# The last sixteen steps of an RNN take their inputs' part from the first sixteen, and twenty of its rows are turned back inside it

## Chip, cores, metric

One core of one Trainium2 chip. The metric is the time of one execution in microseconds (us) on the device; the kernel before was run three times.

## What is computed

Two layers on x, two batches of 2048 tokens with 256 features, all in float32:

```python
x = x + rnn(layernorm(x), Wi, bi, Wh, bh)
x = x + ffn(layernorm(x), Wq, Wk, Ws, Wd, Wv, Wo)

def rnn(x, ...):
    xi = einsum('btd,hd->bth', x, Wi) + bi
    h = tanh(xi[:, t] + h @ Wh.T + bh)          # for each t, from h = 0; all h are the output

def ffn(x, ...):
    q, k = x @ Wq, x @ Wk                        # 8 heads of 64
    gl_v, gl_o = x @ Ws, x @ Wd                  # 5 experts a head
    v = (top2(gl_v) * sigmoid(gl_v)) over x @ Wv # mixed per head
    attn = softmax(q k^T / 8) v
    out = (top2mask(gl_o) over attn) @ Wo
```

## The kernel before

**The RNN in chunks.** The tokens are cut into 128 chunks of L = 32 steps (64 a batch), one chunk on each column of the matmuls, so 32 steps advance all chunks at once. A chunk's start state is that of the chunk before it at its end. To have it, the kernel first runs the last WARM = 16 steps of every chunk from a state of zero (slots 16 to 31 of `h_t`), copies the states over by one chunk (`start_states`), and then runs all 32 steps (`sweep`). At the end the end states are compared with the start states that were used (`diff`, `worst`, `flag`); were one off by more than 2^-21, every engine would run the sweep again, 63 times, under `If(again == 1)`. All engines but GpSimd read the flag and branch on it.

**A step.** TensorE multiplies a step's 128 normalised tokens with Wi (`x_part`, L919) into the two banks of `z`, and adds the state times Wh (`h_part`, L930); ScalarE takes tanh of the two halves (L1173) into `h_t`. Each part is four matmuls; as float32 each shows as two instructions. `x_part` of a step is issued behind `h_part` of the one before. `z` has two pairs of banks, used in turn. The rows of `xn` reach TensorE's layout (`xn_t`) by transposes (`transposes1`, L899) that ScalarE (L1161) and VectorE (L670) copy out of PSUM; rows 16 to 31 come first (GROUPS).

**Turning back.** After the branch `back_to_rows` (L988, two transposes a row) turns the states of a step back into token rows; VectorE adds x (L730, into `x_sb`) and measures the former row (L733). AT_ONCE = 14 rows go in one go, the other 18 between the work of the token stage. GpSimd works mean and deviation out (`statistics` with `rsqrt`, L293 to L300 and L33 to L38, and L572 and L573), for the parts of rows in PARTS, every operation waiting for the one before; ScalarE normalises rows with them (`normalise`, L1199, from `x_sb` into `xn`). SP stores the rows of `x_sb` as x1 for the end of the kernel.

**Token stage.** For each of 16 pairs of rows TensorE transposes them (L899), multiplies with Wv, Ws, Wd (`token_products`, L997), projects the first queries and keys (L789), and finds the first maxima of the scores (L805, reduced by VectorE at L604). VectorE and GpSimd find the two largest gates meanwhile.

**Attention.** 32 units of 16 blocks, in an order that is written out in tables. Scores are seeded with minus their maximum, which is found one unit ahead; AHEAD lists at which steps a third maximum is issued beside the two of a block of two steps. This part runs from about 230 us to the end.

Each engine's queue is in program order, and all waits are semaphores set by hand.

## Time and profile before

| what | value |
|---|---|
| median of 3 runs | 1600.45 us (1600.16 to 1601.74) |
| the profiled execution's own time | 1601.67 us |
| its span in the profile | 1599.7 us |
| TensorE busy | 1525.1 us, 95% of the span |
| ScalarE, VectorE, GpSimd busy | 77%, 66%, 82% |
| the chain that ended last | TensorE 82%, ScalarE 10%, VectorE 4% |
| mean granted TensorE clock | 0.985 |

Busy matmul time counts pipelined instructions, so 95% says only that TensorE rarely rests. The table is over the whole span; the change touches only what lies before 270 us, and that stretch has to be read for itself, from the chain of waits and the timeline.

### The profile page before, as it was taken

The page shows a single profiled execution, that of the slowest core. Times are in us where ns is not written, and L with a number is a line of the kernel's source. Part 1 is how long each engine was busy: PE and PEld are TensorE (multiplying, and loading weights), DVE is VectorE, ACT ScalarE, POOL GpSimd, SP SyncE. Part 2 cuts the span into 40 slices and gives each one's busy share as a digit, 9 for nine tenths or more (in the row PEclk, how much of TensorE's full clock was granted, in tenths as well). Part 3 has the DMA queues.
Part 4 walks back from the last instruction along what each step waited for, and adds up shares of the span by engine and source line. Part 5 has one row for each costly group of instructions (what it writes and reads, how often), then busy time and mean ns, then how long its engine had stood idle before and what let it go on. Part 6 is the DMA issues. An engine that isn't in the chain of part 4 may idle for free.

```text
span 1599.7 us, 23763 instructions
## 1 busy us (share of the span) xinstructions
PE 1525.1 (95%) x7633; PEld 642.2 (40%) x7633; DVE 1054.3 (66%) x1385; ACT 1230.7 (77%) x1551; POOL 1316.6 (82%) x1208
## 2 busy tenths in 40 slices
PE   6989969999999999999999999999999999999997
PEld 5985433333333333333333333333333333333433
DVE  7106568777777777777777776667766677777532
ACT  3334627788888888888888888888888888888883
POOL 1006786889999999999999998888988989998766
PEclk9997969999999999999999999999999999999999
DMA  3005420101111111111111121111221111100112
GB/s 135 0 1 127 130 70 9 32 9 30 30 37 30 31 30 37 30 31 30 37 47 47 47 68 52 52 52 31 72 52 37 33 28 30 31 14 14 34 41 60
DMA packets 79686, 68.38 MB, mean 43 GB/s; under 512 B 34832, under 2 KB 74832, under 8 KB 79056
## 3 DMA queue, kind: packets, MB, share of 16 engines
q1 hardware_dynamic: 79568, 66.94, 15.0%
q8 instruction: 58, 0.95, 0.3%
q14 instruction: 60, 0.49, 0.2%
HBM read 50.55 MB, written 16.37 MB: 42 GB/s over the span
## 4 chain that ended last, share of the span: by engine, by line
PE 82%; ACT 10%; DVE 4%; issue 3%; POOL 1%; DMA 0%; ACTq 0%; DVEq 0%; POOLq 0%
PE av L838 28%; PE s_ps L826 19%; PE mx_ps L805 9%; ACT probs L1098 9%; PE s_ps L789 8%; PE s_ps L919 3%; PE s_ps L930 3%; PE s_ps L997 2%; PE s_ps L892 2%; PE s_ps L846 2%; PE s_ps L852 2%; DVE tops L604 1%; PE s_ps L878 1%; PE mx_ps L892 1%; DVE sum_ps L632 1%
## 5 line engine op out<-in xcount | busy, mean ns | idle before, releaser
L604 DVE TENSOR_REDUCE tops<-mx_ps 128x2 f32<-128x1024 f32 x512 | 625.5, 1222 | 344.6 <-PE mx_ps L805 341.4
L566 POOL TENSOR_TENSOR sum_hi<-sum_hi,probs 128x512 f32<-128x512 f32 x448 | 572.1, 1277 | 108.4 <-ACT probs L1098 95.6
L1098 ACT ACTIVATE probs<-s_ps 128x1024 f32<-128x1024 f32 x512 | 497.2, 1022 | 165.5 <-PE s_ps L826 107.4
L1126 ACT ACTIVATE s_ps<-shift_t 128x1024 f32<-128x1024 f32 x510 | 515.2, 1024 | 45.1 <-DVE y L653 21.1
L826 PE MATMUL s_ps<-q_s,k_s 64*128 64x512 f32 x2048 | 490.2, 597 | 1.7 <-ACT s_ps L1126 1.3
L838 PE MATMUL av<-probs,v_sb 128*64 128x512 f32 x2048 | 490.9, 600 | 0.0
L805 PE MATMUL mx_ps<-k_hi,q_hi 64*128 64x512 f32 x1024 | 293.4, 569 | 19.3 <-DVE tops L604 17.1
L632 DVE TENSOR_TENSOR sum_ps<-probs,sum_ps 128x512 f32<-128x512 f32 x416 | 287.3, 691 | 34.8 <-ACT probs L1098 15.2
L826 PEld LDWEIGHTS s_ps<-q_s,k_s 64*128 64x128 f32 x2048 | 180.2, 185 | 156.1 <-ACT s_ps L1126 109.6
L805 PEld LDWEIGHTS mx_ps<-k_hi,q_hi 64*128 64x128 f32 x1024 | 96.0, 184 | 340.3 <-DVE tops L604 229.8
L838 PEld LDWEIGHTS av<-probs,v_sb 128*64 128x64 f32 x2048 | 132.5, 136 | 249.0 <-issue 232.0
L510 POOL TENSOR_TENSOR mixed_v<-xv_c,gates 128x640 f32<-128x640 f32 x128 | 158.9, 1263 | 10.6 <-DVE gates L724 7.7
L540 POOL TENSOR_TENSOR mixed_o<-o_rows,chosen 128x640 f32<-128x640 f32 x128 | 158.4, 1258 | 8.9 <-ACT o_rows L1150 4.0
L293 POOL TENSOR_TENSOR sm<-st 128x8 f32<-128x8 f32 (+1 forms) x5 | 1.0, 207 | 119.2 <-DVE st L733 118.9
L517 POOL TENSOR_TENSOR mixed_v<-mixed_v 128x512 f32<-128x512 f32 x64 | 82.7, 1292 | 0.5
L1173 ACT ACTIVATE h_t<-s_ps,bias 128x128 f32 (+1 forms) x96 | 30.1, 363 | 57.6 <-PE s_ps L930 56.6
L551 POOL TENSOR_TENSOR acc<-acc,mixed_o 128x640 f32<-128x640 f32 x48 | 74.3, 1548 | 0.2
L546 POOL TENSOR_TENSOR acc<-acc,mixed_o 128x640 f32<-128x640 f32 x48 | 74.0, 1542 | 0.2
L789 PE MATMUL s_ps<-xn_t,w_odd 128*64 128x512 f32 x256 | 63.6, 618 | 2.9
L789 PE MATMUL s_ps<-xn_t,w_even 128*64 128x512 f32 x256 | 61.3, 604 | 2.3
L523 POOL TENSOR_TENSOR v_sb<-mixed_v 128x256 f32<-128x256 f32 x64 | 51.3, 801 | 4.2
L919 PE MATMUL s_ps<-xn_t,wi_sb 128*128 (+1 forms) x384 | 50.7, 275 | 1.7 <-DVE xn_t L670 0.9
(120 smaller groups left out, 1155.4 us busy)
## 6 DMA issues: line engine op xcount, KB each, us to landing
xv_c<-xv_dram SPq DMA_DIRECT2D x64, 320.0 KB, 3.1
shift_t<-shift_dram SPq DMA_DIRECT2D x29, 512.0 KB, 5.2
xv_dram<-tok_sb SPq DMA_DIRECT2D x32, 160.0 KB, 1.8
x_sb<-x SPq DMA_DIRECT2D x4, 1024.0 KB, 7.4
x_dram<-x_sb SPq DMA_DIRECT2D x8, 512.0 KB, 5.9
x<-x_dram SPq DMA_DIRECT2D x32, 128.0 KB, 2.3
out<-y SPq DMA_DIRECT2D x64, 64.0 KB, 2.1
acc_dram<-acc SPq DMA_DIRECT2D x4, 640.0 KB, 3.5
```

What stands on the lines that cost most here:

```text
L510: linked(e.tensor_tensor(mixed_v[:, j], xv_c[t % 3][:, j].unsqueeze(1).to_broadcast([P, 2, E, DH]), gates[:, p // PAIRS, 2 * n + j, p % PA ...
L540: linked(e.tensor_tensor(mixed_o[:, j], o_rows[:, 2 * batch + j].unsqueeze(2).to_broadcast([P, 2, E, DH]), chosen[:, 2 * batch + j].unsque ...
L566: e.tensor_tensor(a, a0, x, ALU.add).then_inc(hi_added, 1)
L604: v.tensor_reduce(tops[:, u % 2, i, c, :], mx_ps[:], AX.X, ALU.max).then_inc(mx_free, 1)
L632: v.tensor_tensor(to[:], x, former, ALU.add).then_inc(lo_added, 1)
L789: ins = mm(bank_of(key)[half, :], w_pair[p % 2][:, k, 0 if what == "k" else 1, half], tokens[:, k, :], start=(k == 0), stop=(k == DC - 1))
L805: ins = mm(mx_ps[:, h, :], q_hi[u % SLOTS][HALVES[h], i * P:(i + 1) * P], k_hi[p % 2][HALVES[h], c * CH:(c + 1) * CH], start=True, stop=True)
L826: mm(s_ps[2 * pair_of(g) + h], k_s[p % 2][HALVES[h], j * P:(j + 1) * P], q_s[u % SLOTS][HALVES[h], :], start=False, stop=True, skip_group_ ...
L838: ins = mm(av[HALVES[h], :], v_sb[p % 2][:, j, h, :], probs[g % PBUF][:, h, :], start=(j == 0), stop=(j == UNIT - 1))
L919: last = nc.tensor.matmul(z[q % 2][m][:, 0:P], wi_sb[:, k, m * P:(m + 1) * P], xn_t[:, k, s, :], start=(k == 0), stop=alone and k == DC - 1)
L1098: a(probs[g % PBUF][:], s_pair[pair_of(g)][:], ACT.Exp, scale=SCALE).then_inc(exp_done, 2)
L1126: a(s_pair[pair_of(g)][:], shift_t[u % 2][:].bitcast(F32), ACT.Copy).then_inc(seed_in, 1)
```

## The change

- The inputs' part of the 16 warm steps is copied by ScalarE from `z` into `xn_t`, over the rows that it came from (`keep_inputs`). `z` gets a third pair of banks (`av`, `sum_ps`), and in the warm steps `x_part` runs two steps ahead instead of one. Loops there are written out.
- In steps 16 to 31 of the sweep there is no `x_part`: VectorE copies the kept part into `z` (`seed_inputs`), TensorE waits for that (`seeded`) and adds the state's part.
- Behind `h_part` of each of these steps TensorE turns one row back (rows 0 to 15); VectorE adds and measures it. Row 16 is turned before the transpose of `worst`, rows 17 to 19 behind it, ahead of the branch. AT_ONCE is 20.
- VectorE works out the statistics of rows 0 to 7 in two pieces, in steps 26 and 28 (`statistics`, `deviations`). GpSimd does the other three parts, after the branch (`cleared`).
- Sums go to `xn` and normalised rows to `x_sb`, the other way round from before. The stores of x1 and the load of the second pair's weights wait for `cleared`. ScalarE waits for the x1 stores before the first exponential instead of the second.
- If the sweep is repeated, the twenty rows are made again.
- AHEAD: one maximum moves from the first block of the attention to its fifth.

```diff
-AT_ONCE = 14
+AT_ONCE = 20
-AHEAD = (0, 2, 16, 18, 20, 22, 32, 34)
+AHEAD = (2, 8, 16, 18, 20, 22, 32, 34)
-        z = [[s_ps[0], s_ps[1]], [s_ps[2], s_ps[3]]]
+        z = [[s_ps[0], s_ps[1]], [s_ps[2], s_ps[3]], [av, sum_ps]]
-        PARTS = [(0, 4), (4, 8), (8, 16), (16, 24), (24, L)]
+        PARTS = [(0, 8), (8, 16), (16, 24), (24, L)]
...
                 def load_weights(p):
                     if p == 1:
-                        sp.wait_ge(back, 1)
+                        sp.wait_ge(cleared, 1)
...
                 def store_rows1(g):
+                    sp.wait_ge(cleared, 1)
                     sp.wait_ge(added, (g + 1) * G)
...
                 pool.wait_ge(ranks_set, E)
-                for n, (lo, hi) in enumerate(PARTS):
+                pool.wait_ge(cleared, 1)
+                for lo, hi in PARTS[1:]:
                     pool.wait_ge(measured, hi)
...
+                def seed_inputs(s, steps):
+                    eng.wait_ge(h_ready, 2 * (steps - 1))
+                    v.tensor_copy(s_pair[s % 2][:, :, 0:P], xn_t[:, :, s, :]).then_inc(seeded, 1)
+
+                def add_row(s):
+                    eng.wait_ge(back, s + 1)
+                    v.tensor_tensor(xn[:, s, :], tp[s % 2][:, 0:D], x_sb[:, s, :], ALU.add).then_inc(added, 1)
+                    if s:
+                        measure(s - 1)
...
                 start_states(WARM)
+                seed_inputs(WARM, WARM + WARM)
+                lo, hi = PARTS[0]
+                for s in range(WARM, L):
+                    if s < L - 1:
+                        seed_inputs(s + 1, WARM + s + 1)
+                    add_row(s - WARM)
+                    if s == WARM + 10:
+                        eng.wait_ge(measured, hi)
+                        statistics(v, link, lo, hi - lo)
+                    elif s == WARM + 12:
+                        deviations(v, link, lo, hi - lo)
+                        v.scalar_tensor_tensor(less[:, lo:hi], mean[:, lo:hi], -1.0, rstd[:, lo:hi], ALU.mult, ALU.mult
+                                               ).then_inc(norm2_known, 1)
...
+                add_row(16)
                 eng.wait_ge(worst_turned, 1)
...
+                for s in range(17, AT_ONCE):
+                    add_row(s)
                 eng.wait_ge(flagged, 1)
                 again = v.value_load(flag[0:1, 0:1], min_val=0, max_val=1)
...
+                eng.sem_inc(cleared, 1)
...
-                sweep(WARM)
+                with pe.Fori(0, WARM // 2 - 1) as i:
+                    h_part(0, i * 2 + WARM, i * 2)
+                    x_part(1, i * 2 + 1)
+                    h_part(1, i * 2 + (WARM + 1), i * 2 + 1)
+                    x_part(0, i * 2 + 2)
+                h_part(0, 2 * WARM - 2, WARM - 2)
+                x_part(1, WARM - 1)
+                h_part(1, 2 * WARM - 1, WARM - 1)
+                for s in range(WARM, L):
+                    pe.wait_ge(seeded, s - WARM + 1)
+                    h_part(s % 2, WARM + s, s)
+                    back_to_rows(s - WARM)
+                back_to_rows(16)
                 pe.wait_ge(mismatch, 1)
                 nc.tensor.transpose(tk[0][0:1, 0:P], worst[:], ident[:]).then_inc(worst_turned, 1)
+                for s in range(17, AT_ONCE):
+                    back_to_rows(s)
                 pe.wait_ge(flagged, 1)
...
+                def keep_inputs(w):
+                    if w:
+                        act.wait_ge(xi_done, w)
+                    else:
+                        act.wait_ge(z_ready, DC)
+                    for m in range(DC):
+                        a(xn_t[:, m, L - WARM + w, :], z[w % 3][m][:, 0:P], ACT.Copy).then_inc(xi_kept, 1)
+
+                keep_inputs(0)
+                for w in range(WARM):
+                    step(w % 3, w, L - WARM + w + 1)
+                    for n in (1, 2) if w == 0 else (w + 2,):
+                        if n < WARM:
+                            keep_inputs(n)
```

How the instructions move. On TensorE, before, the end of the sweep: the last three parts, the transpose of `worst`, and the flag, with what each waits for:

```order
L930 MATMUL s_ps<-h_t,wh_sb 128x128 [waits h_ready]
L930 MATMUL s_ps<-h_t,wh_sb 128x128
L930 MATMUL s_ps<-h_t,wh_sb 128x128 [waits h_ready]
L930 MATMUL s_ps<-h_t,wh_sb 128x128
L919 MATMUL s_ps<-xn_t,wi_sb 128x128 x4
L930 MATMUL s_ps<-h_t,wh_sb 128x128 [waits h_ready]
L930 MATMUL s_ps<-h_t,wh_sb 128x128
L930 MATMUL s_ps<-h_t,wh_sb 128x128 [waits h_ready]
L930 MATMUL s_ps<-h_t,wh_sb 128x128
L970 MATMUL av<-ident,worst 1x128 [waits mismatch]
L972 TENSOR_LOAD flag [waits flagged]
L972 ISA x2
```

Now, at the 17th step of the sweep and the next (L984 is `h_part`, L993 is `back_to_rows`):

```order
L984 MATMUL s_ps<-h_t,wh_sb 128x128
L984 MATMUL s_ps<-h_t,wh_sb 128x128 [waits h_ready,seeded]
L984 MATMUL s_ps<-h_t,wh_sb 128x128
L984 MATMUL s_ps<-h_t,wh_sb 128x128 [waits h_ready]
L984 MATMUL s_ps<-h_t,wh_sb 128x128
L993 MATMUL mx_ps<-ident,h_t 128x128 x2
L984 MATMUL s_ps<-h_t,wh_sb 128x128 [waits h_ready,seeded]
L984 MATMUL s_ps<-h_t,wh_sb 128x128
L984 MATMUL s_ps<-h_t,wh_sb 128x128 [waits h_ready]
L984 MATMUL s_ps<-h_t,wh_sb 128x128
```

The inputs' part (the row with `x4` before) is gone, the wait for the seed stands beside that for the state, and two transposes stand between the parts.

On VectorE, before, from the copies of the start states to the flag, nothing stood between them for the whole sweep:

```order
L678 COPY h_t<-h_t 128x2x63 [waits h_ready]
L678 COPY h_t<-h_t 128x2x63
L687 TENSOR_TENSOR diff<-h_t 128x126 [waits h_ready]
L687 TENSOR_TENSOR diff<-h_t 128x126 [waits dve_chain]
L691 TENSOR_REDUCE worst<-diff 128x1 [waits dve_chain]
L694 TENSOR_REDUCE worst_all<-av 1x1 [waits worst_turned]
L695 TENSOR_SCALAR flag<-worst_all 1x1 [waits dve_chain]
```

Now, in the middle of the sweep (L694 copies the kept inputs into `z`, L698 adds a row, L704 measures one, L301 and L302 are the last two of the eight statistics that stand between them):

```order
L300 TENSOR_SCALAR sm<-sm 128x8 [waits dve_chain]
L301 TENSOR_SCALAR sm<-sm 128x8 [waits dve_chain]
L302 TENSOR_TENSOR sm<-sm 128x8 [waits dve_chain]
L694 COPY s_ps<-xn_t 128x2x128 [waits h_ready,dve_chain]
L698 TENSOR_TENSOR xn<-mx_ps,x_sb 128x256 [waits back]
L704 BN_STATS st<-xn 128x6 [waits added]
L694 COPY s_ps<-xn_t 128x2x128 [waits h_ready]
L698 TENSOR_TENSOR xn<-mx_ps,x_sb 128x256 [waits back]
```

The copy for the next step stands ahead of the addition of this step's row; behind the statistics stands the copy for step 28.

## Rows read from the trace of the kernel before

**Rows 1.** The page, busy tenths in forty slices of 40 us: TensorE's granted clock.

```profile
PEclk9997969999999999999999999999999999999999
```

**Rows 2.** Chain of waits, 100 to 142 us: start, duration, what (us).

```profile
116.07 4.68 issue
...
131.43 1.10 ACT xn L1199 x2
...
132.57 1.12 PE av L899 x4
...
138.82 0.44 PE mx_ps L988 x4
```

**Rows 3.** Timeline, two RNN steps: start, duration, engine, line [idle before, releaser].

```profile
61.71 0.62 ACT L1173 ACTIVATE h_t<-s_ps,bias 128x128 f32 x2 [1.17 <-PE s_ps L930]
62.41 0.97 PEld L930 LDWEIGHTS s_ps<-h_t,wh_sb 128*128 128x128 f32 x8
...
63.49 0.37 ACT L1173 ACTIVATE h_t<-s_ps,bias 128x128 f32 x1 [1.16 <-PE s_ps L930]
```

**Rows 4.** Timeline, last L930, the flag, first instruction after the branch.

```profile
112.44 0.97 PEld L930 LDWEIGHTS s_ps<-h_t,wh_sb 128*128 128x128 f32 x8
...
115.92 0.14 DVE L695 TENSOR_SCALAR flag<-worst_all 1x1 int32<-1x1 f32 x1
120.72 0.71 PEld L988 LDWEIGHTS mx_ps<-ident,h_t 128*128 128x128 f32 x4 [5.34 <-issue]
```

**Rows 5.** Timeline, VectorE's additions of turned rows.

```profile
121.51 0.78 DVE L730 TENSOR_TENSOR x_sb<-mx_ps,x_sb 128x256 f32<-128x256 f32 x2 [5.45 <-PE mx_ps L988]
...
123.39 0.41 DVE L730 TENSOR_TENSOR x_sb<-mx_ps,x_sb 128x256 f32<-128x256 f32 x1
...
124.05 0.41 DVE L730 TENSOR_TENSOR x_sb<-mx_ps,x_sb 128x256 f32<-128x256 f32 x1
```

**Rows 6.** Timeline, GpSimd, first of 23 operations on four rows' statistics.

```profile
124.95 0.20 POOL L293 TENSOR_TENSOR sm<-st 128x4 f32<-128x4 f32 x1 [118.86 <-DVE st L733]
```

**Rows 7.** Stretch: busy us of PE, PEld, DVE, ACT, POOL; clock; DMA share.

```profile
138.00:193.00 55.00, 53.98 (x223) 27.85 (x221) 29.96 (x49) 38.71 (x129) 40.04 (x95) 1.00 0.54 148
```

**Rows 8.** Timeline, token stage: a turned pair of rows and its first addition.

```profile
138.66 0.60 PE L988 MATMUL mx_ps<-ident,h_t 128*128 128x128 f32 x4
...
139.08 0.42 DVE L730 TENSOR_TENSOR x_sb<-mx_ps,x_sb 128x256 f32<-128x256 f32 x1 [0.37 <-PE mx_ps L988]
```

**Rows 9.** Timeline, transposes of the first sixteen rows, and what follows them.

```profile
17.66 0.60 ACT L1161 ACTIVATE xn_t<-mx_ps 128x512 f32<-128x512 f32 x1 [0.26 <-PE mx_ps L899]
...
18.38 1.86 PEld L919 LDWEIGHTS s_ps<-xn_t,wi_sb 128*128 128x128 f32 x16 [1.15 <-issue]
...
30.88 0.91 PEld L899 LDWEIGHTS mx_ps<-ident,xn 128*128 128x128 f32 x8
...
34.48 0.97 PEld L930 LDWEIGHTS s_ps<-h_t,wh_sb 128*128 128x128 f32 x8 [1.23 <-issue]
```

**Rows 10.** Timeline, VectorE: two linked operations, a copy of 512 columns.

```profile
20.58 0.17 DVE L37 TENSOR_SCALAR sm<-sm 128x8 f32<-128x8 f32 x1
20.79 0.17 DVE L38 TENSOR_TENSOR sm<-sm 128x8 f32<-128x8 f32 x1
...
50.84 0.69 DVE L670 COPY xn_t<-mx_ps 128x512 f32<-128x512 f32 x1 [6.32 <-PE mx_ps L899]
```

**Rows 11.** Timeline, first blocks of the attention.

```profile
243.72 1.23 DVE L604 TENSOR_REDUCE tops<-mx_ps 128x2 f32<-128x1024 f32 x1 [2.65 <-PE mx_ps L805]
...
245.00 0.50 PE L805 MATMUL mx_ps<-k_hi,q_hi 64*128 64x512 f32 x2 [1.32 <-DVE tops L604]
```

**Rows 12.** Stretches as in rows 7: transposes alone, the flag, the branch.

```profile
50.00:56.00 6.00, 4.48 (x32) 3.08 (x30) 2.72 (x5) 2.79 (x6) 0.00 (x0) 1.00 0.00 0
113.70:116.50 2.80, 0.27 (x1) 0.08 (x1) 1.42 (x5) 0.45 (x2) 0.00 (x0) 1.00 0.00 0
116.50:120.70 4.20, 0.00 (x0) 0.00 (x0) 0.00 (x0) 0.00 (x0) 0.00 (x0) 0.52 0.02 6
```

More of the change, by code:

```diff
@@ L727, in _ @@
                 eng.wait_ge(ranks_set, E)
-                for s in range(L):
-                    eng.wait_ge(back, s + 1)
-                    v.tensor_tensor(x_sb[:, s, :], tp[s % 2][:, 0:D], x_sb[:, s, :], ALU.add).then_inc(added, 1)
-                    if s:
-                        eng.wait_ge(added, s)
-                        v.bn_stats(st[:, s - 1, :], x_sb[:, s - 1, :]).then_inc(measured, 1)
-                eng.wait_ge(added, L)
-                v.bn_stats(st[:, L - 1, :], x_sb[:, L - 1, :]).then_inc(measured, 1)
+                for s in range(AT_ONCE, L):
+                    add_row(s)
+                measure(L - 1)
                 compare(0)
@@ L894, in project_rows, with transpose_pair @@
                     ins.then_inc(rows_done, 1)
-                def transpose_pair(n, j, normed, done):
+                def transpose_pair(n, j, rows, normed, done):
                     for s2 in range(2):
@@ L912, in transposes1, with x_part, h_part @@
                             pe.wait_ge(tp1_dve, (n - 2 * GJ) // 2)
-                        transpose_pair(n, PAIR_ORDER[n], tp, tp1)
-                def x_part(q, s, alone=False):
+                        transpose_pair(n, PAIR_ORDER[n], xn, tp, tp1)
+                def x_part(q, s, first=False, kept=False):
                     for m in range(DC):
                         for k in range(DC):
-                            last = nc.tensor.matmul(z[q % 2][m][:, 0:P], wi_sb[:, k, m * P:(m + 1) * P],
-                                                    xn_t[:, k, s, :], start=(k == 0),
-                                                    stop=alone and k == DC - 1)
-                        if alone:
+                            last = mm(z[q][m][:, 0:P], wi_sb[:, k, m * P:(m + 1) * P], xn_t[:, k, s, :],
+                                      start=(k == 0), stop=(k == DC - 1))
+                        if first:
                             last.then_inc(z_ready, 1)
-                def h_part(parity, steps, slot):
+                    if kept and not first:
+                        last.then_inc(xi_done, 1)
+                def h_part(q, steps, slot):
                     for k in range(DC):
@@ L929, in h_part @@
                         for m in range(DC):
-                            last = nc.tensor.matmul(z[parity][m][:, 0:P], wh_sb[:, k, m * P:(m + 1) * P],
-                                                    h_t[:, k, slot, :], start=False, stop=(k == DC - 1))
+                            last = mm(z[q][m][:, 0:P], wh_sb[:, k, m * P:(m + 1) * P], h_t[:, k, slot, :],
+                                      start=False, stop=(k == DC - 1), skip_group_check=True)
                             if k == DC - 1:
@@ L990, in back_to_rows @@
                     last.then_inc(back, 1)
+                pe.wait_ge(ident_ok, 1)
+                transposes1(0, GJ)
+                pe.wait_ge(cell_in, 64)
+                pe.wait_ge(tp1_act, GJ)
+                for w in range(WARM + 1):
+                    if w:
+                        pe.wait_ge(xi_kept, DC * w)
+                    if w >= 2:
+                        h_part((w - 1) % 3, w - 1, L - WARM + w - 1)
+                    for n in (0, 1) if w == 0 else (w + 1,):
+                        if n == 2 * GJ:
+                            pe.wait_ge(tp1_act, 2 * GJ)
+                        if n < WARM:
+                            x_part(n % 3, L - WARM + n, first=(n == 0), kept=True)
+                    if w == 6:
+                        transposes1(GJ, 2 * GJ)
@@ new lines, in _ @@
+                pe.wait_ge(flagged, 1)
+                again = nc.tensor.value_load(flag[0:1, 0:1], min_val=0, max_val=1)
+                with pe.If(again == 1):
+                    pe.wait_ge(added, AT_ONCE)
+                    with pe.Fori(0, C - 1) as r:
+                        x_part(0, 0)
+                        pe.wait_ge(started, r * DC + 2 * DC)
+                        for s in range(L):
+                            h_part(s % 2, r * L + (WARM + L + s), s)
+                            if s < WARM - 1:
+                                x_part((s + 1) % 2, s + 1)
+                            elif s < L - 1:
+                                pe.wait_ge(seeded, r * WARM + (WARM + s + 2 - WARM))
+                    pe.wait_ge(h_ready, 2 * (WARM + C * L))
+                    for s in range(AT_ONCE):
+                        if s >= 2:
+                            pe.wait_ge(added_again, s - 1)
+                        for k in range(DC):
+                            last = nc.tensor.transpose(tp[s % 2][:, k * P:(k + 1) * P], h_t[:, k, s + 1, :], ident[:])
+                        last.then_inc(back_again, 1)
+                    pe.wait_ge(added_again, AT_ONCE)
@@ L992, in token_products @@
+                pe.wait_ge(w_tok_in, 16)
                 def token_products(t):
@@ L999, in token_products @@
                     last.then_inc(tok, 1)
-                pe.wait_ge(h_ready, 2 * (WARM + L))
-                for s in range(AT_ONCE):
-                    back_to_rows(s)
                 for j in range(JT):
```

116 lines of the change are left out of this document (50 added, 66 removed).

## Prediction

> **What bounds the kernel now.** I read the busy tenths by slice first [rows 1]: TensorE is at nine tenths nearly everywhere, and its granted clock sags in two of the first slices, so the first 250 us hold what is not matmul-bound. The chain of waits there [rows 2] shows an RNN of 48 steps. A step is eight L919 instructions (inputs' part) and eight L930 (states' part), 0.89 us each, without a gap: TensorE paces it at 1.79 us. Then nothing runs on TensorE from 116.07 to 120.75 ("issue"), and the next pieces that matter are a normalised row at 131.43 and its transpose at 132.57. The timeline of one step [rows 3] gives the slack: both tanhs of a step take 0.62 us from 61.71 and are done at 62.33, the first of them at about 62.08; the next L930 starts at 62.41 because L919 fills TensorE to then, and 1.08 us later, at 63.49, the next tanh starts.
>
> The timeline behind the last step [rows 4]: last L930 at 112.44, flag at 115.92 (written 116.06), next TensorE instruction at 120.72, 4.66 us later: reading the flag and the branch. Then fourteen rows are turned back, added and measured at 0.66 us each [rows 5], and GpSimd, from four rows' statistics, needs a chain of 23 small operations from 124.95 on [rows 6] before the first normalised row can start at 131.43. So 16.5 us lie between the flag and the first transpose of the token stage. That stage is bound by TensorE: 53.98 of 55.00 us busy [rows 7].
>
> **The change, term by term.**
>
> *After the flag: gains 10.5 us.* Twenty rows and the statistics of eight are ready before the branch, so ScalarE may normalise at once after it. What ScalarE needs between flag and first work is not shown, since it waited for the statistics; it lies between nothing and the 15.4 us to 131.43. TensorE's 4.66 us is the same flag, load and branch, and VectorE's first work comes 5.45 us after the flag, also an upper bound [rows 4, 5]. I take 4.66. Two rows are normalised in 1.10 us, TensorE follows 0.04 us later [rows 2]: 5.8 instead of 16.5, a gain of 10.7. The flag itself moves by the net of the next four terms, -3.8 + 3.5 + 0.55 + 0 = +0.25 us: 10.5 remain. VectorE adds rows 17 to 19 first (2 us), so its signal that the branch is over (cleared) comes some 6.5 us after the flag, and GpSimd's 23 operations for rows 8 to 15 at 0.28 us [rows 6] end 13 us after the flag; row 8 is wanted some 17 us after it (5.8, and three pairs of rows at some 3.7 us each, the stage's 55 us over 15 pairs). Covered. On SP's queue the stores of x1 and the load of w_odd now wait for cleared too; what reads them comes in the attention, and the token stores behind them wait for token products that are later still. ScalarE's wait for the x1 stores moves up by one exponential, to the end of the token stage, far behind them.
>
> *The last sixteen steps: saves 3.8 us.* Without L919 a step is bound by its loop: 1.08 us to the first tanh, 0.37 for it [rows 3], and the way back to TensorE: a copy that ends at 18.26 frees TensorE at 18.38, 0.12 us, a normalised row in 0.04 [rows 9, 2]; I take 0.10. That makes 1.55 us, 0.24 less, sixteen times. The turned row costs TensorE 0.22 us (four instructions in 0.44, two a row [rows 2]); 0.89 and 0.22 fit under 1.55. VectorE per step: a copy of 256 columns, between a row's addition (0.41) and the 512-column copy (0.69), taken at 0.42, an addition and a measurement at 0.33 each [rows 5, 10]: 1.1 of 1.55. The row is ready 1.31 us after the step's start (0.42 from TensorE's start on a row to VectorE's [rows 8]), so VectorE is through 0.46 us into the next step, and the seed for the step after stands at 0.94, with 0.61 us to spare.
>
> *Statistics in VectorE's queue: costs 3.5 us.* Linked operations on 8 columns follow each other at 0.205 us [rows 10]. Eight of them after step 26 are 1.65 us, fourteen after step 28 are 2.87. Queued behind them is the seed of the next step but one, and TensorE waits for that: less the spare time, 1.13 and 2.33 us. The second is a pause of TensorE of 2.8 us.
>
> *End of the RNN: costs 0.55.* The last row's addition and measurement stand ahead of the differences (0.25), another pair ahead of the maximum over the turned column (0.3).
>
> *The first sixteen steps: nothing, of three parts.* ScalarE now also copies the inputs' part. The copies start 0.4 us into the next step (0.89 + 1.08 + 0.22 - 1.79, by the timing in [rows 3]) and end before its tanh at 1.08, so TensorE stays the pace. At the start TensorE waits for copies (0.35), and the last step has no L919 before it (1.55 for 0.89: 0.66). Against that stands the stop for eight rows' transposes, now 3.6 us from 30.88 to 34.48, where TensorE waits for ScalarE's fourth copy [rows 9]; the next L930 no longer needs it: -1.0.
>
> *Token stage: saves 1.3.* Six of its 18 turned rows leave it, 0.22 us each [rows 2].
>
> *The maxima moved from the first to the fifth block of attention: saves 0.7.* VectorE is on the chain there, a maximum is 1.23 us, and TensorE waits 1.32 us for one [rows 11]. The bounds are 1.2 gained and as much lost (if it is late where it is put); the next scores also wait for a bank that ScalarE must have seeded, which takes a part of it.
>
> Sum: -10.5 - 1.3 - 0.7 = -12.5 (the RNN's terms are in the 10.5). Against the profiled execution's 1601.67 that is 1589.2; the median stands 1.2 us lower, so **1588.0**.
>
> **The clock, and a rule.** The rows show full clock while TensorE had 4.5 us of 6 busy with transposes alone (50 to 56 us), and half clock, 1.2 for 2.4 GHz, from some 2.8 us with 0.27 busy on [rows 12]. The new steps hold matmuls, transposes and a short pause each, like the first of these stretches, so I expect full clock; the pause of 2.8 us in step 29 resembles the second and can lose it, which would cost the two steps left 0.67 us each. At the start of the token stage half clock is paid now (four transposes take 1.12 us at 132.57 and 0.44 at 138.82 [rows 2]) and will be again, since TensorE rests some 4.5 us before it; not paying it would give 2.4, half of the 5 us or so between these two rows.
> The Trainium skill (TensorE: Matmul & The Clock Gate, Part 4: PE-mode transpose) says that transposes do not count like matmuls as activity for the clock. By that rule the new steps would be filled with nothing that counts, and the sum would be about 1599 instead of 1588; this trace speaks against it, with the clock at 1.00 through six microseconds of transposes.
>
> **Rivals.**
> 1. *Half clock through the last sixteen steps.* Six instructions stand ahead of the first tanh, each 0.11 us longer at half clock: 0.67 a step, 10.7 in all, **1598.8**, no difference. For it: each step now holds a pause, and transposes in place of matmuls. Against: 50 to 56 us [rows 12]. Chance 0.07.
> 2. *ScalarE's way past the branch is longer*, or code loading stalls the new, unrolled steps. Each microsecond costs one; 3 to 5 give **1591 to 1593**. For it: the 4.66 us is TensorE's, not its own, and TensorE itself now enters the branch later, behind rows 17 to 19. Chance 0.15.
> 3. *The stage behind follows differently.* From 195 to 230 us VectorE and TensorE hand maxima to each other, partly at half clock, and where the clock falls may move; 2 to 4 us either way, **1584 to 1592**. Chance 0.08.
> 4. *VectorE becomes the pace, and the kernel slower.* If the seed of a step had to wait for the row turned in the step before it, the loop would be 0.89 + 0.42 + 0.33 + 0.42 + 0.42 + 0.06 = 2.5 us, 1.0 more than 1.55: +15.8, **1603.8**. It decides from 2.33 us a step on. Against: in VectorE's order the seed stands ahead of the row's addition, so the loop closes over two steps. Chance 0.04.
> That the twenty rows are not hidden at all would be rival 4 in another form: VectorE's work for them sets the pace.
>
> **Numbers.** Forecast 0.66, its own range 1585 to 1591: the way back to TensorE at 0.05 or 0.2 (-0.8 to +1.6), the clock (-2.4 to +1.4), the maxima (-0.5 to +1.9). To hold 8 in 10 the range takes in rival 2 and most of 3: 1584.5 to 1594.5; rivals 1 and 4 and the far ends of 2 are left out. A measurement can tell 0.2%, 3.2 us, from no change. Faster by more: forecast, rivals 2 and 3 and a little of 1, 0.91. Within: 0.05. Slower: 0.04.
>
> **What would show it.** Right: L930 to L930 at 1.55 us from the 17th step of the sweep; TensorE's waits for the seed near 1.1 and 2.3 us, and nowhere else; flag within 1 us of 116; first transpose of normalised rows near 122; the same groups of matmuls from there on some 12 us earlier. Wrong: steps above 1.8 us or granted clock 0.5 in them, a first normalised row much behind 121, or a token stage that ends less than 11 us earlier.

## The result and the profile after

| | before | changed |
|---|---|---|
| median of 7 runs | 1601.58 us (1600.06 to 1602.45) | 1594.97 us (1592.30 to 1595.99) |
| ratio, 95% interval | | 0.9959 [0.9948, 0.9971] |
| the profiled execution: own time, span | 1601.67, 1599.7 us | 1594.88, 1592.7 us |

The changed kernel is faster by 6.6 us; the forecast was 12.5 for the profiled execution and a time of 1588.0, with a range from 1584.5 to 1594.5. The seven runs before include the three from above. A second set of runs of the same changed kernel, below, gave 0.9951 [0.9937, 0.9965]. About half of the expected gain did not arrive, and the profile shows where.

The RNN's second half, timeline of the changed kernel (start, duration, engine, line [idle before, releaser]; L984 is the states' part, L993 a turned row, L1236 the tanh, L694 VectorE's copy of the kept inputs, L732 the flag, L1271 ScalarE's normalised rows, L953 their first transposes):

```profile
18.20 3.76 PE L973 MATMUL s_ps<-xn_t,wi_sb 128*128 128x128 f32 x16 [0.78 <-ACT xn_t L1225]
...
84.75 0.97 PEld L984 LDWEIGHTS s_ps<-h_t,wh_sb 128*128 128x128 f32 x8
...
87.39 0.63 ACT L1236 ACTIVATE h_t<-s_ps,bias 128x128 f32 x2 [0.93 <-PE s_ps L984]
87.88 0.97 PEld L984 LDWEIGHTS s_ps<-h_t,wh_sb 128*128 128x128 f32 x8 [0.42 <-issue]
...
106.12 1.16 PE L984 MATMUL s_ps<-h_t,wh_sb 128*128 128x128 f32 x8 [1.26 <-DVE s_ps L694]
...
111.38 2.07 PE L984 MATMUL s_ps<-h_t,wh_sb 128*128 128x128 f32 x8 [2.32 <-DVE s_ps L694]
113.68 2.05 PE L984 MATMUL s_ps<-h_t,wh_sb 128*128 128x128 f32 x8
...
118.79 0.14 DVE L732 TENSOR_SCALAR flag<-worst_all 1x1 int32<-1x1 f32 x1
120.22 2.07 ACT L1271 ACTIVATE x_sb<-xn,sm 128x256 f32<-128x256 f32 x4 [4.00 <-issue]
124.10 1.09 PE L953 MATMUL av<-ident,x_sb 128*128 128x128 f32 x4 [4.10 <-issue]
```

From 86.32 to 103.48 the L984 groups follow each other at 1.56 us (87.88 and 89.44 are two of them), against 1.79 before. TensorE waits twice for VectorE, and the two L984 groups after the second wait take 2.07 and 2.05 us instead of 1.13 to 1.16. The flag is written at 118.93 (before 116.06), and TensorE's first L953 comes 5.17 us later (before 16.5).

Stretches of the same execution (from:to, length, busy us and instructions of PE, PEld, DVE, ACT, POOL, then granted clock, DMA share, GB/s):

```profile
86.00:106.00 20.00, 16.17 (x120) 13.67 (x120) 13.34 (x42) 7.98 (x26) 0.00 (x0) 1.00 0.00 1
109.00:110.50 1.50, 0.06 (x1) 0.00 (x0) 1.26 (x8) 0.38 (x2) 0.00 (x0) 1.00 0.00 0
110.50:111.00 0.50, 0.00 (x0) 0.00 (x0) 0.43 (x4) 0.00 (x0) 0.00 (x0) 0.63 0.00 0
111.00:127.50 16.50, 10.35 (x42) 8.24 (x43) 8.46 (x27) 5.18 (x12) 4.15 (x21) 0.50 0.27 59
```

The clock is full through the new steps, falls to 1.2 GHz inside the second wait, and is back only at about 127.7, in the token stage.

The stages behind, same view (L843 a projection, L859 a maximum's products, L880 the scores, L892 the weighted values). The rows stand at the start of the projections, at the first and third maximum, and in the block of the attention that now holds a third maximum:

```profile
139.24 3.65 PE L843 MATMUL s_ps<-xn_t,w_even 128*64 128x512 f32 x16
147.49 0.50 PE L859 MATMUL mx_ps<-k_hi,q_hi 64*128 64x512 f32 x2
...
156.02 0.50 PE L859 MATMUL mx_ps<-k_hi,q_hi 64*128 64x512 f32 x2 [0.58 <-DVE tops L611]
...
251.46 1.88 PE L880 MATMUL s_ps<-q_s,k_s 64*128 64x512 f32 x8
253.57 0.49 PE L859 MATMUL mx_ps<-k_hi,q_hi 64*128 64x512 f32 x2 [0.24 <-DVE tops L611]
256.10 0.50 PE L859 MATMUL mx_ps<-k_hi,q_hi 64*128 64x512 f32 x2 [2.03 <-DVE tops L611]
256.54 2.87 PE L892 MATMUL av<-probs,v_sb 128*64 128x512 f32 x8
259.33 0.79 PE L859 MATMUL mx_ps<-k_hi,q_hi 64*128 64x512 f32 x2
259.93 2.32 PE L880 MATMUL s_ps<-q_s,k_s 64*128 64x512 f32 x8
```

The same groups in the kernel before, in the same order (L789 a projection, L805 a maximum's products, L826 the scores):

```profile
149.41 3.65 PE L789 MATMUL s_ps<-xn_t,w_even 128*64 128x512 f32 x16
...
165.17 0.49 PE L805 MATMUL mx_ps<-k_hi,q_hi 64*128 64x512 f32 x2
...
261.67 1.88 PE L826 MATMUL s_ps<-q_s,k_s 64*128 64x512 f32 x8
...
267.82 1.88 PE L826 MATMUL s_ps<-q_s,k_s 64*128 64x512 f32 x8
```

Together they give the ledger, changed minus before: first transpose of the token stage 124.10 against 132.57, -8.5; first projection 139.24 against 149.41, -10.2; third maximum 156.02 against 165.17, -9.15; the scores before the changed block 251.46 against 261.67, -10.2; the scores behind it 259.93 against 267.82, -7.9, and -7.5 two blocks on; the end -7.0. So the flag comes 2.9 us late; the part behind it and the token stage gain as forecast; 1 us is lost at the first maxima and 2.7 us around the fifth block.

### The profile page after: what moved, and what is told of

Same layout as the page of the kernel before. It is cut to its first block, busy times and chain, and to the rows that moved or that the text cites. A ratio compares the mean times of both kernels' runs of the same rounds, so it can differ in the third digit from the quotient of the medians.

```text
span 1592.7 us, 23315 instructions
## 1 busy us (share of the span) xinstructions
PE 1515.7 (95%) x7505; PEld 631.4 (40%) x7505; DVE 1067.1 (67%) x1423; ACT 1238.3 (78%) x1583; POOL 1308.5 (82%) x1162
## 4 chain that ended last, share of the span: by engine, by line
PE 68%; ACT 9%; issue 4%; DVE 2%; POOL 1%; ACTq 0%; DVEq 0%
PE av L892 27%; PE s_ps L880 18%; ACT probs L1162 9%; PE mx_ps L859 8%; PE s_ps L843 7%; PE s_ps L946 2%; PE s_ps L900 2%; PE s_ps L906 2%; PE s_ps L932 1%; POOL sum_hi L571 1%; DVE tops L611 1%; DVE sum_ps L639 1%; PE mx_ps L946 1%; POOL mixed_o L545 0%; ACT s_ps L1190 0%
## 5 line engine op out<-in xcount | busy, mean ns | idle before, releaser
L880 PE MATMUL s_ps<-q_s,k_s 64*128 64x512 f32 x2048 | 491.8, 598 | 2.7 <-ACT s_ps L1190 2.3
L892 PE MATMUL av<-probs,v_sb 128*64 128x512 f32 x2048 | 491.9, 601 | 0.0
L859 PE MATMUL mx_ps<-k_hi,q_hi 64*128 64x512 f32 x1024 | 294.8, 572 | 19.4 <-DVE tops L611 18.2
L880 PEld LDWEIGHTS s_ps<-q_s,k_s 64*128 64x128 f32 x2048 | 180.4, 186 | 158.8 <-ACT s_ps L1190 112.3
L892 PEld LDWEIGHTS av<-probs,v_sb 128*64 128x64 f32 x2048 | 132.7, 136 | 249.9 <-issue 231.3
L859 PEld LDWEIGHTS mx_ps<-k_hi,q_hi 64*128 64x128 f32 x1024 | 96.1, 184 | 339.4 <-DVE tops L611 228.1
L843 PE MATMUL s_ps<-xn_t,w_odd 128*64 128x512 f32 x256 | 63.6, 618 | 3.0 <-ACT probs L1162 0.4
L843 PE MATMUL s_ps<-xn_t,w_even 128*64 128x512 f32 x256 | 61.3, 604 | 2.5 <-ACT probs L1162 0.4
L1236 ACT ACTIVATE h_t<-s_ps,bias 128x128 f32 (+1 forms) x86 | 27.2, 364 | 42.5 <-PE s_ps L984 42.4
L984 PE MATMUL s_ps<-h_t,wh_sb 128*128 128x128 f32 (+1 forms) x336 | 47.5, 286 | 6.9 <-DVE s_ps L694 3.6
```

The lines of the kernel that those rows point to most:

```text
L843: ins = mm(bank_of(key)[half, :], w_pair[p % 2][:, k, 0 if what == "k" else 1, half], tokens[:, k, :], start=(k == 0), stop=(k == DC - 1))
L859: ins = mm(mx_ps[:, h, :], q_hi[u % SLOTS][HALVES[h], i * P:(i + 1) * P], k_hi[p % 2][HALVES[h], c * CH:(c + 1) * CH], start=True, stop=True)
L880: mm(s_ps[2 * pair_of(g) + h], k_s[p % 2][HALVES[h], j * P:(j + 1) * P], q_s[u % SLOTS][HALVES[h], :], start=False, stop=True, skip_group_ ...
L892: ins = mm(av[HALVES[h], :], v_sb[p % 2][:, j, h, :], probs[g % PBUF][:, h, :], start=(j == 0), stop=(j == UNIT - 1))
```

## The experiments

All twelve start from the changed kernel. Ratios are to the kernel before on the same chip (0.9959 for the changed kernel); where only spans are given, the kernel was run once.

**1. The maxima back at their rows.**

```diff
-AHEAD = (2, 8, 16, 18, 20, 22, 32, 34)
+AHEAD = (0, 2, 16, 18, 20, 22, 32, 34)
```

> The changed kernel with its eight maxima at their old rows (0, 2, 16, ...), the rest as changed. Theory (from the trace of the changed kernel): in the fifth block of the attention TensorE waits 2.0 us for VectorE at the third maximum, loses its clock until about 3 us later, and 2.75 us are gone there, while the first block gains 0.75; with the old rows the time is 2.0 us lower, about 1593.0, there is no fall of the clock near 258 us of the span, and the stretch from the first product of block 1 to that of block 6 is about 2 us shorter. Rival (the prediction on record): the moved maximum is worth 0.7 us, and the time is 1595.7. Second rival: the fall of the clock there is chance or comes with the shift by 10 us, so that it stays with the old rows too; then the time is 1595.7 as well.

Measured: 1588.81 us, 0.9928 [0.9915, 0.9941]. The block, timeline:

```profile
248.10 1.88 PE L880 MATMUL s_ps<-q_s,k_s 64*128 64x512 f32 x8
...
252.75 0.50 PE L859 MATMUL mx_ps<-k_hi,q_hi 64*128 64x512 f32 x2 [0.17 <-DVE tops L611]
253.09 1.88 PE L880 MATMUL s_ps<-q_s,k_s 64*128 64x512 f32 x8
```

The block takes 4.99 us (248.10 to 253.09) instead of 8.47 (251.46 to 259.93), with no wait of 2 us. The clock does not fall, as stretches of the changed kernel and then of this one show:

```profile
257.00:260.00 3.00, 3.00 (x12) 0.96 (x10) 0.87 (x1) 0.00 (x0) 1.57 (x2) 0.57 0.15 19
```

```profile
247.00:257.00 10.00, 9.42 (x44) 3.08 (x40) 9.16 (x11) 7.66 (x9) 9.89 (x10) 1.00 0.06 10
```

Both rivals fall. The moved maximum costs 3.5 us there and gives 0.7 in the first block. The 5 us between the two medians are more than these 2.8; the profile of this run started the RNN faster, on which more under 9.

**2. The statistics of rows 0 to 7 on GpSimd.** GpSimd's loop now covers all four parts and waits for cleared ahead of the second; VectorE keeps only its copies, additions and measurements.

```diff
-                    if s == WARM + 10:
-                        eng.wait_ge(measured, hi)
-                        statistics(v, link, lo, hi - lo)
-                    elif s == WARM + 12:
-                        deviations(v, link, lo, hi - lo)
...
-                pool.wait_ge(cleared, 1)
-                for lo, hi in PARTS[1:]:
+                for lo, hi in PARTS:
+                    if lo == PARTS[1][0]:
+                        pool.wait_ge(cleared, 1)
```

> The changed kernel with the statistics of rows 0 to 7 on GpSimd while the RNN runs (23 operations of 0.28 us, 6.6 us from about 104 us of the span on), not on VectorE. Theory: both waits of TensorE for the next step's inputs (1.3 and 2.3 us) go, the clock stays at 1.00 to the RNN's last step, so that the last two steps take 1.56 us and not 2.27; the last product comes 5.0 to 5.3 us earlier (from 113.65 to about 108.5), the flag 5.3 to 5.8 us earlier, and the time falls by about 5.5 us to 1589.5. Rival 1: the clock falls at the RNN's end whatever stands before it; only the waits go, and the time falls by 3.6 us to 1591.4. Rival 2: GpSimd's small operations hold up VectorE's copies and the steps come out longer than 1.56 us; the gain is then under 3 us.

Measured: 1587.59 us, 0.9920 [0.9907, 0.9934]. Timeline (the code is five lines shorter there: L979 is L984, L948 is L953):

```profile
106.47 1.13 PE L979 MATMUL s_ps<-h_t,wh_sb 128*128 128x128 f32 x8 [0.21 <-ACT h_t L1231]
108.03 1.13 PE L979 MATMUL s_ps<-h_t,wh_sb 128*128 128x128 f32 x8 [0.21 <-ACT h_t L1231]
...
112.01 0.14 DVE L726 TENSOR_SCALAR flag<-worst_all 1x1 int32<-1x1 f32 x1
...
117.06 1.09 PE L948 MATMUL av<-ident,x_sb 128*128 128x128 f32 x4 [4.08 <-issue]
```

TensorE waits for no seed, the granted clock is 1.00 from 86 to 112 us, and no step is over 1.56 us: the theory holds and both rivals fall. The flag, at 112.15, is 6.8 us earlier than in the changed kernel's profile; 1.8 of that is a faster start of the RNN, 5.0 the statistics.

**3. The second wait filled.**

```diff
+                    for _ in range({28: 10, 30: 18}.get(s, 0)):
+                        nc.tensor.transpose(sum_ps[:, 0:P], ident[:], ident[:])
                     pe.wait_ge(seeded, s - WARM + 1)
```

> The changed kernel with 10 and 18 transposes of the identity, whose result nothing reads, on TensorE ahead of the two waits for VectorE's statistics (1.2 and 2.2 us of work at 0.12 us each). The waits themselves stay. Theory: the clock falls because TensorE stands still in the second wait; with transposes in it the clock stays at 1.00, the last two steps take 1.56 and not 2.27 us, the flag comes 1.4 to 2.3 us earlier, and the time falls by 1.4 to 2.3 us to about 1593. Rival (transposes do not count as activity for the clock): the clock falls as before, and the time stays at 1595. Second rival: the transposes end after the inputs have come; the last steps begin later by some tenths of a us.

Measured: 1592.09 us, 0.9945 [0.9933, 0.9958]. Stretches, the eighteen transposes and what follows up to the flag, and the two last steps:

```profile
108.80:111.00 2.20, 2.15 (x20) 1.91 (x18) 1.86 (x12) 0.51 (x2) 0.00 (x0) 1.00 0.00 0
111.00:117.00 6.00, 3.71 (x27) 2.95 (x27) 4.61 (x16) 1.25 (x4) 0.00 (x0) 1.00 0.00 0
```

```profile
111.31 1.16 PE L984 MATMUL s_ps<-h_t,wh_sb 128*128 128x128 f32 x8 [0.36 <-DVE s_ps L694]
112.91 1.13 PE L984 MATMUL s_ps<-h_t,wh_sb 128*128 128x128 f32 x8 [0.21 <-ACT h_t L1238]
```

The products behind the wait start as late as before (111.31 against 111.38), but the clock stays at 1.00 and the flag comes 1.9 us earlier (117.03), from an equally slow start. So of the 5.0 us that the statistics cost, about 3.1 are the waits and 1.9 the clock that the second of them loses. By the Trainium skill (TensorE: Matmul & The Clock Gate, Part 4: PE-mode transpose) transposes do not count as busy in the same way as other work for the clock. Here 2.1 us of nothing else kept it up, and the measurement decides.

**4 and 5. TensorE's branch with a short body.** The fourth leaves out TensorE's repetition but for its first wait; the fifth leaves out 24 of the 32 steps in it, so that its body has 108 products and transposes instead of 232.

```diff
                 with pe.If(again == 1):
                     pe.wait_ge(added, AT_ONCE)
-                    with pe.Fori(0, C - 1) as r:
...
-                    pe.wait_ge(added_again, AT_ONCE)
```

```diff
-                        for s in range(L):
+                        for s in range(8):
```

> The changed kernel without the repetition of the RNN on TensorE (the body of its branch is one wait; the branch is not taken with these inputs). Leaves out TensorE's share of a repetition. Theory: TensorE's way from the flag to its first transpose of the next stage (5.1 us, of which 4.5 idle with nothing waited for) is spent behind the branch, in the jump over the long body; with a short body it takes about 1.5 us as on ScalarE (1.3), the first transpose comes 2.5 to 3.5 us earlier (the first two normalised rows are ready 2.4 us after the flag), and the time falls by about 2.7 us to 1592.3. Rival: reading the flag into a register is itself slow on TensorE; the gap stays over 4 us and the time at 1595.

> The changed kernel with 8 of the 32 steps in TensorE's repetition (leaves out the other 24 of a repetition, which isn't taken with these inputs); the body is then 108 instead of 232 products and transposes, before it was 256. Measures flag to TensorE's first transpose of the next stage: 4.9 to 5.2 us with the whole body, 2.5 with one wait in its place (there it already waits for ScalarE's rows). Theory A (a fixed price once the code behind the branch isn't there): 4.5 to 5.2 us, as with the whole body. Rival (the price grows with the length jumped over): 2.5 to 3.7 us.

Measured: the fourth 1590.45 us, 0.9932 [0.9918, 0.9945]; the fifth a span of 1589.4. Timelines, first of the fourth, then of the fifth:

```profile
115.84 0.14 DVE L732 TENSOR_SCALAR flag<-worst_all 1x1 int32<-1x1 f32 x1
...
117.26 2.08 ACT L1254 ACTIVATE x_sb<-xn,sm 128x256 f32<-128x256 f32 x4 [3.73 <-issue]
...
118.49 0.63 PE L953 MATMUL av<-ident,x_sb 128*128 128x128 f32 x4 [1.69 <-ACT x_sb L1254]
```

```profile
116.63 0.14 DVE L732 TENSOR_SCALAR flag<-worst_all 1x1 int32<-1x1 f32 x1
...
121.84 1.08 PE L953 MATMUL av<-ident,x_sb 128*128 128x128 f32 x4 [4.25 <-issue]
```

With the body gone TensorE starts 2.5 us behind the flag (115.98 to 118.49), and it is ScalarE's rows that it waits for (the medians are 4.3 us apart by their ratios, the starts 2.65: the rest is not explained, see under 9). With a body of half the length it is 5.07 us, as with the whole (5.17). Experiment 4 refutes its rival, that reading the flag is what is slow; experiment 5 refutes the one that the price grows with the length. The price is that of getting past a body somewhere above a single wait in length, and from 108 to 232 products and transposes it is the same. The Trainium skill (Advanced Engine Details and Errata, Control Flow Timing) has some 0.11 us for a compare-and-branch; the trace has far more here. The same page's ISA Cache section gives a cache of 32 KB, on TensorE of 128 KB, with only two lines, of 256 instructions each. That the code behind a long body has to be loaded after the branch is an inference from this; a fixed price would fit it, but no run here shows the loading itself, nor from which length on it would begin.

**7. A long body on ScalarE.**

```diff
                     act.wait_ge(redone, 1)
+                    for _ in range(1200):
+                        a(ident_r[:], ident[:], ACT.Copy)
```

> The changed kernel with 1200 copies of the identity onto itself behind ScalarE's repetition, in its branch, which isn't taken. Leaves nothing out. Theory (the price is that of the jump over a long body, on whichever engine): ScalarE's first normalised row starts 4 to 5 us after the flag instead of 1.29, and the stage behind starts later by 0.5 to 1.5 us. Rival (TensorE is the slow one, its body only adds to it): ScalarE stays at 1.3 us.

Measured: span 1588.0 us. ScalarE's row is

```profile
119.99 2.07 ACT L1273 ACTIVATE x_sb<-xn,sm 128x256 f32<-128x256 f32 x4 [5.85 <-issue]
```

With the flag at 116.59 that is 3.40 us behind it, against 1.29: 2.1 us more, where 2.7 to 3.7 were expected. A long body costs on ScalarE too, but less than on TensorE, and why is open. TensorE's start did not move (4.96 us behind the flag), though the last it now waits for is ScalarE.

**8. GpSimd holds its rank counting until all comparisons are there.**

```diff
-                        pool.wait_ge(compared, (E - 1) * n + d)
+                        pool.wait_ge(compared, (E - 1) * (n + 1))
```

> The changed kernel with GpSimd waiting for all of VectorE's comparisons of a part before it counts ranks, not for each. Theory (the two engines hold each other up on the tiles' memory): VectorE's three longer comparisons after the first maximum take 0.36 to 0.44 us again, not 1.0 to 1.5, and the second and third maximum come 0.3 and 1.0 us sooner against the first (from 151.61 - 147.49 = 4.12 to 3.8, and from 8.53 to 7.5). Rival: the comparisons are slow for another reason (the token columns just written), and they stay over 1 us. The time itself moves by less than the runs can tell.

Measured: span 1587.6 us. VectorE's comparisons, before, changed, and with the ranks held (timelines, one fence each):

```profile
157.77 0.44 DVE L711 TENSOR_TENSOR wh_sb<-logit 128x256 f32<-128x256 f32 x1
158.13 0.39 DVE L711 TENSOR_TENSOR above<-logit 128x128 f32<-128x128 f32 x1
```

```profile
147.58 1.49 DVE L770 TENSOR_TENSOR wh_sb<-logit 128x256 f32<-128x256 f32 x1
148.99 1.43 DVE L770 TENSOR_TENSOR above<-logit 128x128 f32<-128x128 f32 x1
```

```profile
148.03 0.45 DVE L770 TENSOR_TENSOR wh_sb<-logit 128x256 f32<-128x256 f32 x1
148.39 0.38 DVE L770 TENSOR_TENSOR above<-logit 128x128 f32<-128x128 f32 x1
```

The third maximum comes 7.50 us behind the first (155.43 - 147.93), not 8.53: the theory's numbers. In the kernel before, GpSimd's statistics ran until 158.3 and held its first counting back to 158.54, behind VectorE's comparisons; in the changed kernel they end at 142.5, the counting starts at 147.29, and the two engines meet. The Trainium skill (SBUF — State Buffer, Who interferes with whom) says that these two share a port that one of them holds exclusively for a whole instruction; the trace agrees, with 1.49 us for a comparison of 0.44.

**9. The changed kernel once more**, no edit.

> The changed kernel as it is, once more. Says how far one execution of it stands from another. Theory: the same waits at the same places, 1.26 us and 2.3 us in the RNN's second half, 2.0 us in the fifth block; what differs is where the clock is back after a wait, so that spans differ by 1 to 3 us with every wait alike; the median is 0.996 of the kernel before. If the profile's first 16 products of the RNN take 2.0 us instead of 3.8, the flag comes 1.8 us or more before 118.9. Rival: other waits in it, or a median more than 3 us from 0.996.

Measured: 1593.17 us, 0.9951 [0.9937, 0.9965]; span 1591.5, the same waits (1.26 and 2.33 us), flag at 119.24. The first products of the RNN are what differs between profiles: in this one and in five others of the fourteen 16 products take some 3.75 us, in the other eight, the kernel before among them, 2.02 us:

```profile
18.41 2.02 PE L919 MATMUL s_ps<-xn_t,wi_sb 128*128 128x128 f32 x16 [0.78 <-ACT xn_t L1161]
```

The transposes ahead of them take 3.5 to 3.8 us for 16 in all of them, twice their later time, so by these durations the clock rises either just before the products or just behind them, which is 1.8 us. (The profile's own row reads 1.00 there in both cases, so this rests on the durations alone.) Kernels whose instructions are the same up to this point are found on both sides, which speaks for chance; but no kernel was seen with both, and the changed one was slow in both its profiles. In experiments 1 and 4, which started fast, the medians gained 2.2 and 1.6 us more than the traces behind the start explain, which would fit a start that belongs to the kernel; experiment 12 started slowly and is the fastest of all, which would not. Whether the 1.8 us are part of the changed kernel's median is open. In its profile they are.

**10. Seventeen rows before the branch.**

```diff
-AT_ONCE = 20
+AT_ONCE = 17
```

> The changed kernel with 17 rows turned back before the branch instead of 20 (the last three go back into the stage behind). Forecast's price of a row: 0.22 us, so the stage from its first transpose to the first product of the projections is 0.66 us longer at the same clock; 15.14 us in the changed kernel (124.10 to 139.24) become 15.8. Rival: the rows lie beside waits there too, and the stage stays at 15.1; or VectorE's three additions, gone from behind the flag, let the stage start earlier and win it back.

Measured: span 1590.1 us; the stage takes 16.64 us (121.67 to 138.31). Its clock was half for 5.44 us of that, in the changed kernel for 3.6:

```profile
121.67:127.11 5.44, 5.28 (x21) 4.35 (x22) 3.41 (x11) 2.29 (x6) 2.27 (x12) 0.50 0.94 205
127.11:138.31 11.20, 11.20 (x55) 7.31 (x53) 7.48 (x22) 6.67 (x26) 5.13 (x25) 1.00 0.85 215
```

Four executions with twenty rows tell what this costs: 15.14, 15.33, 15.82 and 16.03 us with 3.6, 4.1, 5.1 and 5.5 us at half clock, so 0.5 us for each, and 13.3 for none. By that 16.64 is 13.9 at the full clock: the three rows cost 0.6 to 0.7 us, as forecast (0.66). The kernel before, with 16.84 and 4.55, comes to 14.6, so the six rows gave 1.2 to 1.3 of the 1.3 forecast. TensorE came 5.04 us behind the flag, so VectorE's three additions are no part of its way. Both rivals fall.

**11. The statistics late on VectorE**: the sums behind the inputs of the last step, the deviations behind the flag.

```diff
-                    if s == WARM + 10:
+                    if s == L - 2:
...
                 v.tensor_scalar(flag[:], worst_all[:], TOLERANCE, None, ALU.is_gt).then_inc(flagged, 1)
+                deviations(v, link, lo, hi - lo)
```

> The changed kernel with VectorE's two pieces moved to where nobody waits for it: the sums (1.6 us) behind the inputs of the RNN's last step, the deviations (2.6 us) behind the flag, ahead of rows 17 to 19. Theory: TensorE's waits of 1.26 and 2.3 us and the fall of the clock go; the last product comes as with GpSimd's statistics (about 108.0 where the RNN started at the full clock, 109.8 where at half), the flag at 112.2 to 112.7; ScalarE's first normalised row comes 2.4 to 2.8 us after the flag instead of 1.3, which costs nothing, since TensorE comes 4.9 us behind the flag anyway. The time is that of the statistics on GpSimd, ratio 0.992, about 1587.6. Rival 1: the sums delay row 15 and the difference, the flag comes 1 us later and the ratio is 0.9926. Rival 2: rows 17 to 19 come late and hold TensorE before the branch by 2.6 us; ratio 0.9935.

Measured: 1592.74 us, 0.9947 [0.9934, 0.9961]. The waits went, but both rivals came true, and the time of the theory did not. Timeline:

```profile
110.28 1.13 PE L983 MATMUL s_ps<-h_t,wh_sb 128*128 128x128 f32 x8 [0.21 <-ACT h_t L1235]
...
115.00 0.14 DVE L728 TENSOR_SCALAR flag<-worst_all 1x1 int32<-1x1 f32 x1
...
118.24 0.69 PE L992 MATMUL mx_ps<-ident,h_t 128*128 128x128 f32 x2 [3.29 <-DVE xn L698]
123.02 1.09 PE L952 MATMUL av<-ident,x_sb 128*128 128x128 f32 x4 [4.09 <-issue]
```

No step waits, but the flag (115.14) is 1.0 us later than in experiment 12 (114.11, from an equally slow start; 0.3 of it stood already at the last step), and row 19 waits 3.29 us for VectorE's addition of row 17, behind the deviations. TensorE enters the branch only after that row, and pays its way past the body from there: 123.02 against 119.34.

**6 and 12. The parts together**: the old maxima and GpSimd's statistics; and, in 12, the held ranks as well. The edits are those of 1, 2 and 8.

> The changed kernel with the maxima at their old rows and the statistics of rows 0 to 7 on GpSimd during the RNN, the two together. Theory: the two act in different stages and add up: 6.1 us under the changed kernel for the statistics and 2.0 to 2.7 us for the maxima, ratio to the kernel before about 0.9905, or some 1585.0 us with the kernel before at 1600.3. Rival: the fifth block's loss comes back by another wait (VectorE is 1.1 us late where GpSimd's work meets its gates), and the time stays at 1587.5.

> The changed kernel with the maxima at their old rows, the statistics of rows 0 to 7 on GpSimd, and GpSimd holding its rank counting until all comparisons of a part are there. Theory: the third maximum comes 1.0 us earlier than without the last of the three, as measured alone (7.50 instead of 8.53 us behind the first); the ratio to the kernel before falls from 0.9893 by 0.0006 to 0.9887, which the runs can hardly tell. Rival: what the held ranks delay (the gates of the fifth block) gives it back.

Measured: 1584.38 us, 0.9893 [0.9876, 0.9909], and 1581.65 us, 0.9879 [0.9864, 0.9894]. The first adds up as expected (1585.0 us, 0.9905). The second is the fastest of all, 20 us under the kernel before and 13 under the changed one; its distance to the first, 0.0014, is more than the theory's 0.0006 and less than the intervals can tell.

## Why the prediction was wrong

It is faster, as forecast, but by half as much, and 0.5 us outside the range. Two steps of the prediction failed, the statistics in VectorE's queue and the moved maximum. Taken from the two profiles, span against span (-7.0 for -12.5), by the prediction's own steps:

- *After the flag*, forecast -10.7, measured -11.3 (16.5 to 5.17). The sum held, its reason did not. ScalarE is past the branch after 1.29 us, not 4.66, and has rows ready; TensorE's own way past its branch is what ends last, as experiment 4 shows. The prediction had TensorE start 0.04 us behind ScalarE's rows, and so looked at the wrong engine. Rival 2, built on ScalarE, did not come.
- *The last sixteen steps*, forecast 1.55 us and -3.8, measured 1.56 and -3.6. Rival 1, half clock through them, is refuted by 1.00 from 86 to 106 us, and with it the time of 1599 by the rule of the Trainium skill; rival 4 as well.
- *Statistics in VectorE's queue*, forecast +3.5, measured about +5.0: **the step that failed first.** The waits came nearly as computed: the two steps that hold them are 1.08 and 2.14 us longer than 1.56 (106.12 against 103.48, 111.38 against 107.68), for 1.13 and 2.33. (With its own spare time of 0.61 us the sum should have read 1.04 and 2.26.) But the prediction wrote that the pause "can lose" the clock and took nothing for it in the sum, only up to +1.4 in its range, though its own row 12 showed a pause of 2.8 us followed by half clock. It did lose it, and that cost 1.9 us (experiment 3).
- *End of the RNN*, forecast +0.55, measured +0.6 (4.12 us from the last L979 to the flag in experiment 2, 3.51 before).
- *The first sixteen steps*, forecast 0, measured -0.9 where the start is equally fast (last L984 before the new steps at 82.96 in experiment 1, its counterpart before at 83.84), and +0.9 in the changed kernel's profile with its slow start. The 1.8 us between the two belong to no step of the forecast; they are the slow start of the RNN, and whether that is chance is open (experiment 9).
- *Token stage*, forecast -1.3, measured -1.2 for the rows, and -0.5 for a shorter stretch at half clock. Experiment 10 confirms the price of a row, 0.22 us.
- *The maxima*, forecast -0.7, bounds 1.2 each way, measured +2.8: **the step with the wrong sign.** The first block gave 0.7 as computed. In the fifth VectorE needs 1.22 us for each maximum and 1.48 for its sum, and a third maximum there overfills it by 2.0 us; TensorE stood still that long and lost the clock for 3 us more. That is 3.5 us in all. The bound of 1.2 took the wait alone, for one maximum, and left the clock out.
- *Not forecast at all*: VectorE's comparisons beside GpSimd's counting, +1.0 to the third maximum (experiment 8), of which some 0.3 had come back at the scores before the fifth block. GpSimd finished earlier as wanted, and its next work fell on VectorE's.

That adds up: +1.8 (start), -0.9, -3.6, +5.0, +0.6 is the flag's +2.9; -11.3, -1.7, +0.7 and +2.0 (maxima, net, with 1.2 us that the fifth block saves, as VectorE's first operation on the gates there takes 0.19 us instead of 1.30 (why is open), and some tenths lost in the two blocks behind) leave -7.4, and the rest of the attention takes 0.4. That last part was not traced further: the distance to the kernel before drifts by some 1 us between 300 and 970 us, in nearly the same places in every variant, and then partly back.

What stays open is how far an average differs from one profile. Half clock follows several waits before the fifth block too, and how long it lasts varies: between 100 and 300 us the changed kernel's profile has 48 us at half clock, experiment 8's 41 and experiment 1's 34. Experiment 8's span is 5 us under the changed kernel's, of which the held ranks explain 1. Experiment 1's 5 us, for 2.8 explained, may be of this kind or hold the start of the RNN.

## What to carry to other kernels

Price a wait of the matmul engine twice: its length, and the half-clock time behind it where rows show that a pause of that length drops the clock; here that was 1.9 us on 3.1 in one place and 1.5 on 2.0 in the other. Before moving work onto an engine, lay its operations of that block end to end against the block, and ask what the engine that becomes free earlier will now run beside. A branch that is never taken costs each engine its way past the body, and the time differs between engines; the longest of them, here TensorE's, is the one that has to be hidden.

## What the runs showed of the hardware

- From the flag to the first work behind an untaken branch: ScalarE 1.29 us with its own body, 3.40 with 1200 more instructions; TensorE 4.7 to 5.4 with its whole body (7.9 in experiment 11, where a row holds it up before the branch), 5.07 with half of it, at most 2.5 with a single wait.
- With 18 transposes of the identity in 2.13 us and nothing else, TensorE's granted clock stayed at 1.00; where TensorE stood still in the same place it fell to 0.50.
- A VectorE comparison of 256 columns takes 0.44 us alone and 1.49 beside GpSimd's counting; small operations of GpSimd (8 columns, 0.20 us each) beside VectorE's copies did no harm, with the steps still at 1.56 us.
- The first 16 products of the RNN take 2.02 us in eight profiles and some 3.75 in six, also in kernels whose instructions are the same up to there.
